# Gate by a reciprocal on VectorE, and another fused form for the router's dot product

**Profile.** One profiled execution on the slowest core, in us unless ns is written; L12 is line 12 of the kernel. 1 busy time (PEld: TensorE's weight loads), 2 busy tenths in 40 slices (PEclk: granted clock), 3 DMA queues, 4 the chain that ended last, 5 costly groups with the idle time before them and its releaser, 6 DMA issues.

```text
span 1862.5 us, 27950 instructions
## 1 busy us (share of the span) xinstructions
PE 1384.3 (74%) x9218; PEld 956.4 (51%) x9218; DVE 1441.0 (77%) x1950; ACT 1357.5 (73%) x1993; POOL 617.8 (33%) x451
## 2 busy tenths in 40 slices
PE   1858768884799759994899759984999658837645
PEld 0635536662676437662676347652775336416332
DVE  6347679998797888888997898888797879983340
ACT  0479999996698759986798859985798759921101
POOL 3423125533443334424444334424353023212300
PEclk9978858985799859995899769995899659958858
DMA  3322123423255424543265425443265215425624
GB/s 115 125 74 78 41 77 108 136 85 103 70 187 166 129 80 137 176 153 113 78 205 153 129 92 158 148 149 115 80 204 157 93 34 165 162 77 159 201 63 131
DMA packets 140699, 228.31 MB, mean 123 GB/s; under 512 B 18241, under 2 KB 51521, under 8 KB 140517
## 3 DMA queue, kind: packets, MB, share of 16 engines
q1 hardware_dynamic: 128436, 205.02, 33.9%
q0 software_dynamic: 12080, 21.15, 4.6%
HBM read 156.74 MB, written 86.11 MB: 130 GB/s over the span
## 4 chain that ended last, share of the span: by engine, by line
PE 48%; ACT 17%; issue 17%; DVE 14%; DMA 2%; POOL 1%; ACTq 0%; DVEq 0%; SPq 0%; POOLq 0%
PE ps_t L641 8%; PE ps_b L641 8%; PE ps_z L659 6%; PE ps_p L641 5%; PE ps_f L782 5%; PE ps_f L775 4%; ACT u L526 4%; PE ps_y L672 4%; ACT decay L482 4%; ACT u L535 4%; DVE states L937 3%; DVE one_hot L895 2%; PE ps_b L710 2%; DVE one_hot L892 2%; PE ps_x L691 1%
## 5 line engine op out<-in xcount | busy, mean ns | idle before, releaser
L937 DVE TENSOR_TENSOR_SCAN states<-decay,states 128x1024 f32<-128x1024 f32 x256 | 623.8, 2437 | 53.6 <-ACT decay L482 52.8
L659 PE MATMUL ps_z<-db_parts,head_sel 64*128 64x512 f32 x512 | 217.2, 509 | 152.7 <-ACT u L526 134.9
L526 ACT ACTIVATE u<-ps_z 128x1024 f32<-128x1024 f32 x256 | 261.5, 1021 | 94.0 <-PE ps_z L659 71.9
L482 ACT ACTIVATE decay<-u,a_t 128x1024 f32<-128x1024 f32 x256 | 293.3, 1146 | 0.0
L476 ACT ACTIVATE states<-u 128x1024 f32<-128x1024 f32 x256 | 270.3, 1056 | 0.0
L535 ACT ACTIVATE u<-u 128x1024 f32<-128x1024 f32 x256 | 270.1, 1055 | 0.3
L434 POOL TENSOR_TENSOR q_xd<-q_xd,y_now 128x512 f32<-128x512 f32 x64 | 88.2, 1377 | 427.6 <-DMA q_xd<-skip 426.1
L659 PEld LDWEIGHTS ps_z<-db_parts,head_sel 64*128 64x128 f32 x512 | 88.3, 215 | 250.7 <-ACT u L526 176.9
L672 PE MATMUL ps_y<-states,c_now 128*32 128x128 f32 x4096 | 166.4, 313 | 39.3 <-DVE picked L963 35.8
L419 POOL TENSOR_TENSOR xn<-xn,dp_row 128x512 f32<-128x512 f32 x64 | 100.8, 1575 | 247.5 <-PE ps_x L691 247.3
L672 PEld LDWEIGHTS ps_y<-states,c_now 128*32 128x32 f32 x4096 | 123.7, 124 | 94.1 <-issue 55.8
(11 more groups left out here) (168 smaller groups left out, 2898.6 us busy)
## 6 DMA issues: line engine op xcount, KB each, us to landing
ffn_w<-W SPq DMA_DIRECT2D x128, 512.0 KB, 4.2
embedded<-emb SPq DMA_DIRECT2D x64, 256.0 KB, 2.4
skip<-xn SPq DMA_DIRECT2D x64, 256.0 KB, 3.2
gates<-gate SPq DMA_DIRECT2D x64, 256.0 KB, 4.2
q_xd<-skip SPq DMA_DIRECT2D x64, 256.0 KB, 3.9
q_gate<-gates SPq DMA_DIRECT2D x64, 256.0 KB, 4.3
q_h<-embedded SPq DMA_DIRECT2D x64, 256.0 KB, 2.8
normed<-x SPq DMA_DIRECT2D x64, 256.0 KB, 4.2
```

What stands on the lines that cost most here:

```text
L482: act.activation(a[:, h % ASLOTS, :], u[:, h % USLOTS, :], ACT.Exp, scale=a_t[:, h:h + 1]).then_inc(s_a, 1)
L526: act.activation(now, z, ACT.Exp).then_inc(s_zr, 1)
L659: pe.matmul(ps_z[:, half, :], head_sel[:, h:h + 1].broadcast_to([2 * H, P]), db_parts[:, DM * half:DM * half + DM], start=False, stop=True ...
L937: dve.tensor_tensor_scan(s, a[:, h % ASLOTS, :], s, 0.0, ALU.mult, ALU.add).then_inc(s_scan, 1)
```

**Old kernel.**

| | before |
|---|---|
| median of 3 runs | 1864.13 us (1863.75 to 1867.52) |
| profiled execution | 1864.22 us, span 1862.5 us |
| TensorE matmuls busy | 1384.3 us (74%) |
| VectorE busy | 1441.0 us (77%) |
| ScalarE busy | 1357.5 us (73%) |
| GpSimd busy | 617.8 us (33%) |
| chain that ended last | PE 48%, ACT 17%, issue 17%, DVE 14% |

**Reference program.**

```python
h = W_adapted[x]                                   # [8, 1024, 512]
xl = layernorm(h)
B_ssm, C_ssm, delta_bias = split(xl @ Wx)          # 128, 128, 32 columns
gate = sigmoid(xl @ Wg + bg)                       # <- the gate
delta = softplus(delta_bias[..., :, None] + B_ssm[..., None, :])
hst = exp(d_t * A) * hst + d_t * d_t               # scan over 1024 tokens, 32 heads x 128
y = einsum('blhn,bln->blh', hs, C_ssm)
h = h + ((y[..., None] + xg * Dp).reshape(...) * gate) @ Wo
x = layernorm(h)
logits = x @ Wr + br                               # <- the router's dot product
weights, idx = top_k(logits, 128)
out = x added to h, softmax(weights) * (gelu(x[idx] @ W1 + b1) @ W2 + b2) scattered on it
```

**Modification.** The gate becomes 1 / (1 + exp(-v)): ScalarE makes the exponential and adds one in a second instruction of the same step, and VectorE takes the reciprocal where it took the minimum. The logarithm and the second exponential are gone from ScalarE's step 9 + 3t, and the store of the gate is issued one step earlier. The router's dot product is a `scalar_tensor_tensor` with an accumulator, and the bias is added by an instruction of its own, behind a wait.

```diff
-                            if h == pre_step(t) + 6:
+                            if h == pre_step(t) + 5:
                                 wait(sp, s_gr, n + 1)
                                 sp.dma_start(gate_dram[rows(b + 1, t), :], gate[:, t % 2, :]).then_inc(s_gs[t % 2], 16)
...
                                 act.activation(gate[:, t % 2, :], ps_t[:, :], ACT.Exp, scale=-1.0).then_inc(s_ge, 1)
+                                wait(act, s_ge, n + 1)
+                                act.activation(gate[:, t % 2, :], gate[:, t % 2, :], ACT.Identity, bias=1.0).then_inc(s_gm, 1)
...
-                            if h == pre_step(t) + 5:
-
-                                wait(act, s_gm, n + 1)
-                                act.activation(gate[:, t % 2, :], gate[:, t % 2, :], ACT.Ln, bias=1.0).then_inc(s_gl, 1)
-                                wait(act, s_gl, n + 1)
-                                act.activation(gate[:, t % 2, :], gate[:, t % 2, :], ACT.Exp, scale=-1.0).then_inc(s_gr, 1)
...
                             if h == pre_step(t) + 4:
-                                wait(dve, s_ge, n + 1)
-                                dve.tensor_scalar(gate[:, t % 2, :], gate[:, t % 2, :], BIG, None, ALU.min).then_inc(s_gm, 1)
+                                wait(dve, s_gm, n + 1)
+                                dve.reciprocal(gate[:, t % 2, :], gate[:, t % 2, :]).then_inc(s_gr, 1)
...
-                                dve.tensor_tensor_reduce(out=one_hot[:, 0:4, :].rearrange("p t c -> p (t c)"), in0=x2[:, q, :], in1=wr_row[:, :], scale=1.0,
-                                                         scalar=br_c, op0=ALU.mult, op1=ALU.add,
-                                                         accum_out=logit[:, t:t + 1]).then_inc(s_lg, 1)
+                                dve.scalar_tensor_tensor(one_hot[:, 0:4, :].rearrange("p t c -> p (t c)"), x2[:, q, :], 1.0, wr_row[:, :],
+                                                         ALU.mult, ALU.mult, accum_out=dot[:, t:t + 1]).then_inc(s_dot, 1)
+                                wait(dve, s_dot, n + 1)
+                                dve.tensor_scalar(logit[:, t:t + 1], dot[:, t:t + 1], br_c, None, ALU.add).then_inc(s_lg, 1)
```

More of the change, by code:

```diff
@@ L132, in build @@
         stats2, mv2, rstd2 = sb("stats2", [P, 2, 6]), sb("mv2", [P, 2, 2]), sb("rstd2", [P, 2])
-        logit = sb("logit", [P, TILES])
+        logit, dot = sb("logit", [P, TILES]), sb("dot", [P, TILES])
         rank = sb("rank", [P, 8, TILES])
@@ L176, in build @@
         s_pt, s_xth, s_xtl, s_pp, s_pe = sem("pre_t"), sem("xt_hi_ready"), sem("xt_lo_ready"), sem("pre_proj"), sem("pre_evac")
-        s_pg, s_ge, s_gm, s_gl, s_gr = sem("gate_mm"), sem("gate_exp"), sem("gate_min"), sem("gate_ln"), sem("gate_ready")
+        s_pg, s_ge, s_gm, s_gr = sem("gate_mm"), sem("gate_exp"), sem("gate_plus_one"), sem("gate_ready")
         s_mx, s_ind, s_cnt, s_tot, s_flag = sem("max_ready"), sem("unsafe_ready"), sem("unsafe_count"), sem("unsafe_total"), sem("flag_ready")
@@ L189, in build @@
         s_wo, s_h1, s_st2, s_mv2, s_ln2, s_rs2 = sem("wo_done"), sem("h1_ready"), sem("stats2_ready"), sem("mv2_ready"), sem("lnv2_ready"), sem("rstd2_ready")
-        s_x2, s_lg, s_base = sem("x2_ready"), sem("logit_ready"), sem("base_ready")
+        s_x2, s_dot, s_lg, s_base = sem("x2_ready"), sem("dot_ready"), sem("logit_ready"), sem("base_ready")
         s_store = [sem("store_even"), sem("store_odd")]
@@ L594, in one @@
                                 act.activation(rstd[:, q:q + 2], rstd[:, q:q + 2], ACT.Exp, scale=-0.5).then_inc(s_rs, 1)
-                        for t in range(TILES):
-                            n = TILES * (b + 1) + t
-                            if h == pre_step(t) + 5:
-                                wait(act, s_gm, n + 1)
-                                act.activation(gate[:, t % 2, :], gate[:, t % 2, :], ACT.Ln, bias=1.0).then_inc(s_gl, 1)
-                                wait(act, s_gl, n + 1)
-                                act.activation(gate[:, t % 2, :], gate[:, t % 2, :], ACT.Exp, scale=-1.0).then_inc(s_gr, 1)
                     if post:
```

**Estimate beforehand.** In the gate stretch three engines are almost full, with the chain TensorE's; VectorE's extra 2.7 us per tile, less usable idle time, leaves 2.2 us. 48 x 2.2 = 106 us plus some 5 us gives 1975 us, range 1852 to 2035 us.

**Effect.** Run time went up by 2.0%.

The kernel with the change takes 1899.99 us (median of 4 runs, 1899.18 to 1904.56), against 1863.94 us before: a ratio of 1.0195, 95% interval 1.0174 to 1.0216. It is 36 us slower. The profiled execution took 1899.39 us, its span is 1897.6 us.

What follows compares the result with a forecast made beforehand.

Steps and rivals of the forecast that it cites:

- TensorE paces the stretch, and a lighter ScalarE buys little: Gate-work stretch, 66 us for four tiles: TensorE busy 98% leads the chain; ScalarE's 0.64 us saved per tile buys little alone.
- the reciprocal takes 3.6 us, the middle between 0.6 and 6.7 us: VectorE's gate reciprocal over 512 columns: the open term, bounded from one-column instructions of 148 to 161 ns.
- the costly case: Reciprocal as an iterative divide with repeat count 8, per the Trainium skill; the side of the 6.7 us bound.
- the router's new form gains at most 0.3 us per tile: Router on VectorE: 1337 ns reduction replaced by a form near 0.8 us, plus a 0.15 us add and its wait.
- the sum: VectorE's extra work per tile: 3.6 - 0.68 - 0.2 = 2.7 us, for reciprocal, removed minimum and router gain.
- 2.2 us of time per tile in all 48 tiles of passes 1 to 6, 106 us: VectorE's extra 2.7 us per tile, partly absorbed by 1.5 us idle; 2.2 taken, over six passes of eight tiles.
- the 1.2 us that the forecast held for the least: Time added per tile if all of VectorE's idle 1.5 us is usable; 2.7 us if none is.
- 5 us more from the first two passes: First two passes, where VectorE has room: some 5 us added to the 106 us.
- the other side: Reciprocal streams like the minimum: VectorE gains 0.3, ScalarE 0.64 us per tile, 1855 us; faster by over 0.2% given 0.32.

**Why the forecast had the direction right and the size wrong.**

**The main cause.** The change made the kernel slower, 1863.94 to 1899.99 us, because VectorE's reciprocal of a 128x512 tile takes 3331 ns where the minimum took 679 ns. With the minimum put back in its place and all else of the change kept, the kernel took 1854.61 us, ratio 0.9925 to the kernel before, against 1.0195 for the full change. So the reciprocal costs about 50 us (43 to 58, as the two ratios are from different chips; 43.5 us between the two profiled spans), and the rest of the change gives back about 14 us (0.75% of 1867 us).

**Forecast: TensorE paces the stretch, and a lighter ScalarE buys little.** The second half was right. The first holds for passes with the feed-forward layer and not for pass 1, as shown below. ScalarE lost 28.8 us of busy time with the full change (1357.5 to 1328.7), 0.45 us per tile where 0.64 was forecast, and a kernel with that relief and the router's new form, but the minimum in place of the reciprocal, stood at 0.9925 of before where the router's form alone stood at 0.9945: 0.2%, inside the intervals.

**Forecast: the reciprocal takes 3.6 us, the middle between 0.6 and 6.7 us.** Near, at 3.33 us, by luck. The trace before had eight reciprocals over one column only, 148 to 161 ns, the same as a copy's 155 ns. The 13 ns between the shortest and the longest of them were taken as the most that a column can cost; but they are the scatter of equal instructions and say nothing of a second column, so neither the 6.7 us nor the middle had a ground. The Trainium skill, "VectorE: DVE Perf Modes", section "First, the fixed hardware budget", has the instruction as an iterative divide with a repeat count of 8. No run here shows the count itself. The trace has (3326 - 155) / 511 = 6.2 ns per column, 5.8 times the 1.06 ns per column of a plain two-tensor instruction (676 ns at 512 columns, 1221 ns at 1024): the costly case, as the forecast took the page to say.

**Forecast: the router's new form gains at most 0.3 us per tile.** Slightly more, alone: 67.9 us of VectorE's time where 90.7 us stood, 0.36 us per tile before its extra wait. In the full change the new form took 76.4 us (57.5 + 13.7 + 5.2), a gain of 0.22 us per tile, and the sum had used 0.2. By itself it made the kernel 0.55% faster (1856.33 us, ratio 0.9945), 10 us.

**Forecast: 2.2 us of time per tile in all 48 tiles of passes 1 to 6, 106 us. This is the step that failed.** The 2.2 us are VectorE's extra 2.7 us per tile less the part of its idle time that can take them up, and that part was mis-sized. Measured against the kernel before, passes 1 to 6 grew by 40.8 us, 0.85 us per tile. The idle time was read from one stretch of four tiles with 5.9 us idle, 1.5 us per tile, and taken for every tile. It holds for no pass as a whole: per tile VectorE was idle 1.0 us in pass 1 and 3.8 us in passes 2 to 6 (152.5 us in 40 tiles). The passes differ in what else bounds them:

- In pass 1, without the feed-forward layer, VectorE was already full, busy 158.7 of 166.4 us before. The pass grew by 14.8 us, 1.9 us per tile where 2.2 was forecast. Against the kernel with the minimum in the reciprocal's place, 21.5 us more work on VectorE made 20.7 us more time: almost all of it.
- In passes 2 to 6, which have the feed-forward layer, the later tiles are paced by TensorE. The windows view gives the sixth and seventh stretch from gate to gate of pass 4, first in the kernel before, then in the changed kernel (stretch and its length; then busy us of TensorE, its weight loads, VectorE, ScalarE and GpSimd; granted clock, DMA share, GB/s):

```profile
1002.10:1036.80 34.70, 34.70 (x220) 21.93 (x219) 27.96 (x31) 29.35 (x44) 8.27 (x5) 1.00 0.56 183
```

```profile
1027.86:1062.45 34.59, 34.59 (x220) 21.84 (x219) 32.52 (x34) 28.29 (x42) 8.28 (x5) 1.00 0.59 183
```

Before, TensorE is busy all 34.7 us of these two tiles, VectorE 28.0 us: 3.4 us idle per tile, more than the 2.65 us that the reciprocal adds. After, the same two tiles take 34.6 us, with VectorE busy 32.5: here the reciprocal cost nothing, and so it was in each of passes 2 to 6 (34.7 before, 34.6 after). The first four stretches of pass 4, from which the forecast had read its idle time, grew from 70.3 to 74.8 us. Over the five passes the growth was 26.0 us, 0.65 us per tile and so below the 1.2 us that the forecast held for the least; against the kernel with the minimum, 109.1 us more VectorE work made 27.3 us more time.

That TensorE's feed-forward work is a large part of what hid it is shown by taking most of that work away: the same swap of minimum for reciprocal then cost 94 us (1790.46 to 1884.42 us) and not 50, and in passes 2 to 6 it turned 60% of VectorE's extra work into time and not 25%. What hid the other 40% stays open. A rival, that the loss came from the reciprocal's place ahead of the residual add, fell: with the reciprocal moved behind it the kernel took 1925.55 us, ratio 1.0324, slower and not faster.

**Forecast: 5 us more from the first two passes.** They did not grow: pass 1 began at 259.3 us before and at 258.4 us after.

**Forecast: the other side, a reciprocal as cheap as the minimum, gives 1855 us.** That condition was not met. The kernel with the minimum in its place, where the reciprocal's cost is the minimum's, took 1854.61 us.

**What to carry to other kernels.**

A cost on an engine that is nearly full has to be laid against that engine's idle time pass by pass: the same 3.3 us reciprocal became time almost whole in the pass where VectorE was already full, and by a quarter where TensorE had more to do. One stretch, even a clean one of four tiles, does not stand for the kernel: the busy time of each kind of pass has to be read for itself. Here a logarithm and an exponential on ScalarE at 0.63 us each were the cheaper way to a reciprocal of a 128x512 tile: with the gate change alone the kernel took 1921.65 us, ratio 1.0279.

**What the runs showed of the hardware that was not expected.**

- A column of the reciprocal takes 5.8 times as long as one of a two-tensor instruction, with hardly any spread: 3319 to 3353 ns in 64 instructions of 128x512, while the minimum in the same place took 393 to 1443 ns.
- Two fused forms of one dot product over 128x512 differ much: the custom reduction had a median of 1198 ns (750 at least), `scalar_tensor_tensor` with an accumulator 693 ns (691 at least). Some instructions of either form are much longer, up to 3490 ns for the custom one before and 3503 ns for the other in the full change; what stretches them was not tried.
- The new router form was worth 0.55% alone and, by two ratios from different chips, 0.8% beside the reciprocal. Whether a saving on VectorE counts for more once VectorE is the full engine is not shown by this, as the intervals overlap (0.31 to 0.78% and 0.4 to 1.2%).
